# Staging the gather index on ScalarE and sharing one root and one reciprocal in a two-part graph network

## What was changed

ScalarE copies the index column of an X gather into `gstage` right behind the XR copy of the same slot, one quad ahead; GpSimd only waits for it. In the third layer the sum of squares of the layer's own tile `j` and that of the second normalisation of tile `j - 2` are put side by side in `roots`, and one Sqrt and one Reciprocal of two columns serve both. VectorE's order of the steps at the end of a tile changes with it, and ScalarE's order at the end of the layer. The square of the second normalisation writes to a PSUM bank instead of `SQ`.

```diff
+        roots = sb("roots", [P, QUAD, 3, 2], F32)
+        def y_root(j, k):
+            return roots[:, (j + 3) % QUAD, k, 0:1]
 # GpSimd
-            def stage_x(q, j):
-                nc.gpsimd.tensor_copy(gstage[:, j:j + 1], pos_read_i[:, ds(QUAD * q + j, 1)]).then_inc(x_staged, 1)
...
                 wait_alone(pool, xr_ready, n + 1)
-                stage_x(q, j)
                 wait_alone(pool, x_staged, n + 1)
 # ScalarE, split
                     nc.scalar.copy(XR[:, j, :], X[:, j, :, :].rearrange("p c k -> p (c k)")).then_inc(xr_ready, 1)
+                    if l == 0 and not is_last(q):
+                        nc.scalar.copy(gstage[:, j:j + 1], pos_read_i[:, ds(QUAD * q + QUAD + j, 1)]).then_inc(x_staged, 1)
...
+            def x1_square(l, q, j):
+                act.wait_ge(y_mean, QUAD * q + j + 1 + LAG)
+                nc.scalar.activation(banks[7][:, :], Y[:, j, :], ACT.Square, bias=ystat[:, j, 1:2],
+                                     accum_out=y_root(j, 0)).then_inc(y_squared, 1)
             def x1_root(l, q, j):
-                act.wait_ge(y_mean, QUAD * q + j + 1 + LAG)
-                nc.scalar.activation(SQ, Y[:, j, :], ACT.Square, bias=ystat[:, j, 1:2],
-                                     accum_out=ystat[:, j, 2:3]).then_inc(y_squared, 1)
                 act.wait_ge(y_squared, QUAD * q + j + 1 + LAG)
-                nc.scalar.activation(ystat[:, j, 3:4], ystat[:, j, 2:3], ACT.Sqrt,
+                nc.scalar.activation(y_root(j, 1), y_root(j, 0), ACT.Sqrt,
                                      bias=eps[:, 0:1], scale=1.0 / D).then_inc(y_std, 1)
             def back(l, q, j):
                 n = (l * NQ + q) * QUAD + j
                 act.wait_ge(hb_ready, n + 1 + HB_CREDIT)
-                if l < LA:
+                if l == LA - 1:
+                    slot = (j + 1) % QUAD
+                    nc.scalar.activation(SQ, HB[:, j % 2, :], ACT.Square,
+                                         accum_out=roots[:, slot, 0, 1:2]).then_inc(sq_ready, 1)
+                    act.wait_ge(y_squared, QUAD * q + j - 1 + LAG)
+                    act.wait_ge(sq_ready, n + 1)
+                    nc.scalar.activation(roots[:, slot, 1, :], roots[:, slot, 0, :], ACT.Sqrt,
+                                         bias=eps[:, 0:1], scale=1.0 / D).then_inc(std_ready, 1)
+                elif l < LA:
...
                 if l == LA - 1:
-                    lagged(3, l, q, j, x1_root)
+                    lagged(3, l, q, j, x1_square)
...
+            act.wait_ge(pos_ready, 1)
+            for j in range(QUAD):
+                nc.scalar.copy(gstage[:, j:j + 1], pos_read_i[:, j:j + 1]).then_inc(x_staged, 1)
             split(0, 0, 0)
+            nc.scalar.copy(gstage[:, 0:1], pos_read_i[:, QUAD:QUAD + 1]).then_inc(x_staged, 1)
...
+                if l == LA - 1:
+                    x1_square(l, NQ - 1, 1)
                 if l < L - 1:
                     back(l, NQ - 1, QUAD - 1)
                 if l == LA - 1:
-                    for j in range(QUAD):
-                        normalise_x1(l, NQ - 1, j)
-                        if j < QUAD - 1:
-                            x1_root(l, NQ - 1, j + 1)
+                    normalise_x1(l, NQ - 1, 0)
+                    for j in (2, 3):
+                        x1_square(l, NQ - 1, j)
+                        x1_root(l, NQ - 1, j)
+                        normalise_x1(l, NQ - 1, j - 1)
+                    normalise_x1(l, NQ - 1, QUAD - 1)
 # VectorE
             def reciprocal_std(l, q, j):
                 dve.wait_ge(std_ready, (l * NQ + q) * QUAD + j + 1)
-                v.reciprocal(stat[:, j % 2, 2:3], stat[:, j % 2, 1:2]).then_inc(rstd_ready, 1)
+                if l == LA - 1:
+                    slot = (j + 1) % QUAD
+                    v.reciprocal(roots[:, slot, 2, :], roots[:, slot, 1, :]).then_inc(rstd_ready, 1)
...
-                return (3, x1_reciprocal_std), (2, residual), (3, x1_scale), (1, reciprocal_std)
+                return (2, residual), (1, reciprocal_std), (3, x1_scale)
```

More of the change, by code:

```diff
@@ L57, in build_gnn @@
         banks = [ctx.enter_context(nc.psum_tensor(f"bank{i}", [P, 512], F32)) for i in range(8)]
-        N_CONSTS = 12
+        N_CONSTS = 13
         A_COUNT = 2
@@ L547, in _ @@
             nc.gpsimd.memset(pos_read_i[:, :], 0).then_inc(consts_made, 1)
-            assert N_CONSTS == 12
+            nc.gpsimd.memset(roots[:, :, :, :], 1.0).then_inc(consts_made, 1)
+            assert N_CONSTS == 13
             pool.wait_ge(first_ready, 1)
@@ L1256, in _ @@
             act.sem_inc(xr_ready, XR_CREDIT)
-            act.sem_inc(y_std, LAG)
             act.sem_inc(y_squared, LAG)
@@ L1290, in normalise_x1 @@
                 nc.scalar.activation(OUT[:, j, :], Y[:, j, :], ACT.Relu, bias=ystat[:, j, 5:6],
-                                     scale=ystat[:, j, 4:5]).then_inc(out_ready, 1)
+                                     scale=y_root(j, 2)).then_inc(out_ready, 1)
+            def x1_square(l, q, j):
+                act.wait_ge(y_mean, QUAD * q + j + 1 + LAG)
+                nc.scalar.activation(banks[7][:, :], Y[:, j, :], ACT.Square, bias=ystat[:, j, 1:2],
+                                     accum_out=y_root(j, 0)).then_inc(y_squared, 1)
             def x1_root(l, q, j):
-                act.wait_ge(y_mean, QUAD * q + j + 1 + LAG)
-                nc.scalar.activation(SQ, Y[:, j, :], ACT.Square, bias=ystat[:, j, 1:2],
-                                     accum_out=ystat[:, j, 2:3]).then_inc(y_squared, 1)
                 act.wait_ge(y_squared, QUAD * q + j + 1 + LAG)
-                nc.scalar.activation(ystat[:, j, 3:4], ystat[:, j, 2:3], ACT.Sqrt,
+                nc.scalar.activation(y_root(j, 1), y_root(j, 0), ACT.Sqrt,
                                      bias=eps[:, 0:1], scale=1.0 / D).then_inc(y_std, 1)
@@ L1780, in _ @@
             dve.sem_inc(p_added, 1)
-            for late in (rstd_ready, h_scaled, h_shifted, x1_ready, y_mean, y_rstd, y_norm):
+            for late in (rstd_ready, h_scaled, h_shifted, x1_ready, y_mean, y_norm):
                 dve.sem_inc(late, LAG)
@@ L1793, in reciprocal_std @@
                 dve.wait_ge(std_ready, (l * NQ + q) * QUAD + j + 1)
-                v.reciprocal(stat[:, j % 2, 2:3], stat[:, j % 2, 1:2]).then_inc(rstd_ready, 1)
+                if l == LA - 1:
+                    slot = (j + 1) % QUAD
+                    v.reciprocal(roots[:, slot, 2, :], roots[:, slot, 1, :]).then_inc(rstd_ready, 1)
+                else:
+                    v.reciprocal(stat[:, j % 2, 2:3], stat[:, j % 2, 1:2]).then_inc(rstd_ready, 1)
             def scale(l, q, j):
                 dve.wait_ge(rstd_ready, (l * NQ + q) * QUAD + j + 1 + LAG)
-                v.scalar_tensor_tensor(T1, HB[:, j % 2, :], stat[:, j % 2, 2:3], gain[:, l, :],
+                rstd = roots[:, (j + 1) % QUAD, 2, 1:2] if l == LA - 1 else stat[:, j % 2, 2:3]
+                v.scalar_tensor_tensor(T1, HB[:, j % 2, :], rstd, gain[:, l, :],
                                        ALU.mult, ALU.mult).then_inc(h_scaled, 1)
@@ L1825, in x1_reciprocal_std @@
             def x1_reciprocal_std(l, q, j):
-                dve.wait_ge(y_std, QUAD * q + j + 1 + LAG)
-                v.reciprocal(ystat[:, j, 4:5], ystat[:, j, 3:4]).then_inc(y_rstd, 1)
+                dve.wait_ge(y_std, j - 1)
+                v.reciprocal(y_root(j, 2), y_root(j, 1)).then_inc(y_rstd, 1)
+                dve.wait_ge(y_rstd, j - 1)
             def x1_scale(l, q, j):
-                dve.wait_ge(y_rstd, QUAD * q + j + 1 + LAG)
-                v.tensor_tensor(ystat[:, j, 5:6], ystat[:, j, 1:2], ystat[:, j, 4:5], ALU.mult).then_inc(y_norm, 1)
+                if j < 2 or not (is_last(q) and q == NQ - 1):
+                    dve.wait_ge(rstd_ready, (l * NQ + q) * QUAD + j + 3 + LAG)
+                v.tensor_tensor(ystat[:, j, 5:6], ystat[:, j, 1:2], y_root(j, 2), ALU.mult).then_inc(y_norm, 1)
             def add_bias(l, q, j):
@@ L1993, in last_tiles @@
                             reciprocal_std(l, q, j)
+                            x1_scale(l, q, 1)
                         shift_up(l, q, k)
                         residual(l, q, k)
-                        x1_reciprocal_std(l, q, k - 1)
                         x1_mean(l, q, k)
-                        x1_scale(l, q, k - 1)
-                    x1_reciprocal_std(l, q, j)
-                    x1_scale(l, q, j)
+                    for k in (j - 1, j):
+                        x1_reciprocal_std(l, q, k)
+                        x1_scale(l, q, k)
                 if l < LA:
```

## What the kernel has to compute

```python
edge_index = jnp.stack([src, dst])
h = jnp.maximum(_layernorm(x), 0.0)
x = x + _L0_gnn_ref(h, edge_index, W_l, W_r, b, ln_g, ln_b)
h = jnp.maximum(_layernorm(x), 0.0)
x = x + _L1_gnn_ref(h, Ws_self, Ws_neigh, bs, src, dst)

# _L0_gnn_ref, three times:
agg = segment_sum(x[src], tgt) * inv_cnt
h = agg @ W_l[i].T + x @ W_r[i].T + b[i]
h = relu(layernorm(h) * ln_g[i] + ln_b[i])
x = h + x_in
# _L1_gnn_ref, three times (relu not in the last):
neigh = segment_sum(h[src], dst) * inv_deg
h = h @ Ws_self[l] + neigh @ Ws_neigh[l] + bs[l]
```

## The kernel as it stood

| what | value |
|---|---|
| time, median of 3 runs | 2548.52 us (2547.8 to 2549.63) |
| the profiled execution's own time | 2552.8 us |
| its span | 2550.9 us |
| PE busy | 2291.0 us (90%) |
| VectorE busy | 1665.6 us (65%) |
| ScalarE busy | 1198.8 us (47%) |
| GpSimd busy | 1017.4 us (40%) |
| mean granted TensorE clock | 0.965 |

### One profiled run, no edit

One profiled execution on the slowest core, in us unless ns is written; L12 is line 12 of the kernel. 1 busy time (PEld: TensorE's weight loads), 2 busy tenths in 40 slices (PEclk: granted clock), 3 DMA queues, 4 the chain that ended last, 5 costly groups with the idle time before them and its releaser, 6 DMA issues.

```text
span 2550.9 us, 49011 instructions
## 1 busy us (share of the span) xinstructions
PE 2291.0 (90%) x11146; PEld 1858.1 (73%) x11147; DVE 1665.6 (65%) x3227; ACT 1198.8 (47%) x2510; POOL 1017.4 (40%) x1215
## 2 busy tenths in 40 slices
PE   3336899899999999989899899999999999999998
PEld 2235677678787887766788688888788888877786
DVE  9867787567998777888677644444444445655454
ACT  2444454445565555889777633333333333112222
POOL 0674655555643320584654310311301310464533
PEclk9857999899999999999999999999999999999999
DMA  7484664443755543999889775644755553796653
GB/s 244 174 280 153 164 172 133 112 156 104 202 164 155 145 156 96 231 292 272 219 203 236 192 203 161 154 137 132 193 169 171 141 147 120 255 294 191 175 162 107
DMA packets 215598, 456.80 MB, mean 179 GB/s; under 512 B 29919, under 2 KB 31575, under 8 KB 210402
## 3 DMA queue, kind: packets, MB, share of 16 engines
q1 hardware_dynamic: 153042, 310.02, 36.1%
q0 software_dynamic: 62480, 145.96, 25.8%
HBM read 287.44 MB, written 168.92 MB: 179 GB/s over the span
## 4 chain that ended last, share of the span: by engine, by line
PE 57%; DVE 12%; issue 11%; DMA 6%; POOL 5%; ACT 4%; POOLq 2%; DVEq 1%; ACTq 0%; SPq 0%
PE bank L1125 16%; PE bank L1127 16%; PE bank L1126 16%; PE bank L1091 5%; PE bank L1117 3%; DMA X<-h 2%; DVE work L1798 2%; DVE mvb L1446 1%; DVE work L1803 1%; DVE work L1840 1%; DVE xlo L1787 1%; POOL X L664 1%; ACT work L1296 1%; DMA nrow<-node_tab,tstage 1%; DMA X<-in_x 1%
## 5 line engine op out<-in xcount | busy, mean ns | idle before, releaser
L1267 ACT CAST xhi<-bank 128x512 fp32r<-128x512 f32 x480 | 281.6, 587 | 693.4 <-PE bank L1091 690.6
L1840 DVE TENSOR_TENSOR work<-bank,bias 128x512 f32<-128x512 f32 x480 | 331.0, 690 | 374.3 <-PE bank L1127 369.2
L1787 DVE TENSOR_TENSOR xlo<-bank,xhi 128x512 fp32r<-128x512 f32 x480 | 329.7, 687 | 192.9 <-ACT xhi L1267 192.6
L705 POOL DMA_INDIRECT G<-h,stage_i x192 | 205.5, 1070 | 619.7 <-DVE V L1901 549.1
L1125 PE MATMUL bank<-W,xhi 128*128 128x512 f32 x960 | 407.0, 424 | 20.3 <-DVE xlo L1787 20.3
L1126 PE MATMUL bank<-W,xhi 128*128 128x512 f32 x960 | 384.9, 401 | 0.0
L1127 PE MATMUL bank<-W,xlo 128*128 128x512 f32 x960 | 384.6, 401 | 0.0
L1091 PE MATMUL bank<-ident,X 128*128 128x128 f32 x1920 | 292.2, 275 | 51.4 <-DMA X<-h,gstage 19.3
L1091 PEld LDWEIGHTS bank<-ident,X 128*128 128x128 f32 x1920 | 236.3, 141 | 132.3 <-issue 46.4
L1342 ACT CAST vhi<-bank 128x512 fp32r<-128x512 f32 x192 | 112.7, 587 | 433.1 <-PE bank L1117 433.1
L1125 PE MATMUL bank<-wspare,xhi 128*128 128x512 f32 x640 | 265.4, 415 | 8.2 <-DVE xlo L1787 8.2
(11 more groups left out here) (290 smaller groups left out, 4690.8 us busy)
## 6 DMA issues: line engine op xcount, KB each, us to landing
h<-OUT SPq DMA_DIRECT2D x400, 256.0 KB
X<-h SPq DMA_DIRECT2D x400, 256.0 KB, 4.0
x<-Y SPq DMA_DIRECT2D x80, 256.0 KB
XR<-x SPq DMA_DIRECT2D x80, 256.0 KB, 2.8
X<-in_x SPq DMA_DIRECT2D x10, 1024.0 KB, 7.0
XR<-in_x SPq DMA_DIRECT2D x10, 1024.0 KB
h<-G SPq DMA_DIRECT2D x10, 1024.0 KB, 4.9
h<-OUT SPq DMA_DIRECT2D x10, 1024.0 KB, 4.8
```

What stands on the lines that cost most here:

```text
L705: pool.indirect_dma_start(out=G[:, j, :], out_offset=None, in_=H[l], in_offset=bass.IndirectOffsetOnAxis(ap=stage_i[:, j:j + 1], axis=0)). ...
L1267: nc.scalar.copy(xhi[:, j % 2, :, :].rearrange("p c k -> p (c k)"), psT[j % 2][:, :]).then_inc(xhi_ready, 1)
L1787: v.tensor_tensor(xlo[:, j % 2, :, :].rearrange("p c k -> p (c k)"), psT[j % 2][:, :], xhi[:, j % 2, :, :].bitcast(F32).rearrange("p c k - ...
L1840: v.tensor_tensor(HB[:, j % 2, :], psH[j % 2][:, :], bias[:, l, :], ALU.add).then_inc(hb_ready, 1)
```

## Expected

It took PE's gather waits behind GpSimd's order to limit the first layer, and ScalarE, VectorE and PE, with DMA near its limit, the third. 8 + 3 + 1 = 12 us off gave 2537 us, range 2522 to 2547 us.

## Measured

Change in run time: -0.76%.

| | before | after |
|---|---|---|
| time, median | 2548.16 us (2545.19 to 2549.63, 4 runs) | 2528.05 us (2527.53 to 2530.42, 4 runs) |
| the profiled execution's own time | 2552.8 us | 2527.82 us |
| its span | 2550.9 us | 2526.0 us |
| ratio, 95% interval | | 0.9924 [0.9907, 0.9942] |

A forecast was written before the change was run, and what follows sets the result against it.

The forecast's parts named there:

- GpSimd's copy to cost about 0.7 us for each of 80 tiles: First layer: moving the index copy and its extra half microsecond off GpSimd saves about 0.7 us per tile, 80 tiles.
- ScalarE's tiny copy to be free: First layer: ScalarE, at 4 and 5 tenths, gains a tiny copy behind the XR copy at no cost.
- about half of the 19.3 us that PE waits for gathers of X to come back, 8 us: First layer: a 0.7 us lead against 1.1 us average stalls recovers about half; neighbour gathers take some back, 8 us counted.
- the third layer 3 us: Third layer: a Sqrt and a Reciprocal less per tile, some 14 us over 48 light tiles, but only 3 us counted.
- DMA to hold the rest: Third layer: DMA share 0.95 to 1.09 and PE's 17.1 us of X-load waits, which shorter ScalarE work moves little.
- no longer waits for the root ahead of the residual: Third layer, VectorE: a wait dropped, counted with the saved Sqrt and Reciprocal as some 14 us over 48 light tiles.
- 1 us at the end of the third layer: Third layer's end: last normalisation loses one root and one wait ahead of the next layer's low weights, 1 us.

## Review

### Why the prediction was right in direction and range, and where it missed

The main cause: in the first layer GpSimd copied one index column for each gather of X and then stood still until its own copy was complete, 0.8 us each, 61.3 us in all over the layer (75 waits). It issues the gathers, the neighbour rows and the table lookups in one order, so all of these came late. With the copy on ScalarE the first layer went from 414.0 to 391.1 us. The kernel before with that edit alone took 0.9901 of its time (95% interval 0.9882 to 0.9919, 2526.13 for 2552.18 us), the one with the shared root and reciprocal alone 0.9996 (0.9987 to 1.0005). With a copy put back on GpSimd that no gather waits for, the first layer took 396.3 us, so about 18 of the 23 us are the wait and 5 are the copy and the wait instruction put in with it; measured from the two other kernels with the changed first layer (387.7 and 390.2 us) the latter are 6 to 9 us.

- The prediction took GpSimd's copy to cost about 0.7 us for each of 80 tiles, and ScalarE's tiny copy to be free. Right. In the changed kernel a gather starts 0.30 us after the end of the one ahead of it. ScalarE's busy time in the layer rose by about 6 us, and nothing shows a wait for it but 4.3 us, 4 times, on GpSimd.
- It took about half of the 19.3 us that PE waits for gathers of X to come back, 8 us. The wait did halve, to 9.1 us. But the term was mis-sized: the layer gained 23 us. It counted only the wait that names X. GpSimd's order also feeds the neighbour rows (PE waiting for `V` went from 9.2 to 6.4 us) and the regularity of the tiles (waiting for the low part, 7.4 to 2.5 us): with the 10.2 us of the gathers, 17.9 us of PE's idle time went. The same 1815 matmuls also took 5.0 us less, as PE ran a little more at the higher of its two clocks, 2.4 GHz. In the kernel before PE was busy for 10.2 of the 16 us from 446 us on, and the granted clock was 0.74 in the 16 us after; over the whole layer it was 0.98 in the light tiles and 0.97 in the heavy ones, and 0.99 and 0.98 after the change. The Trainium skill, "TensorE: Matmul & The Clock Gate", Part 1, section "What's actually happening", says that the clock is set by how busy PE has been recently; the trace agrees with it in these stretches.
- It gave the third layer 3 us and took DMA to hold the rest. Missed, in size and in reason. The change gained nothing there: 419.4 us before and 419.9 after, 422.3 us with the shared root and reciprocal alone, 417.9 us in a third kernel with the same steps. ScalarE's work for a light tile did shrink, and for short stretches tiles came every 3.45 us for 3.75. In the others they came every 4.07 us, slower than the 3.86 us of before. What took it back is VectorE's order, which the prediction counted as a gain ("no longer waits for the root ahead of the residual"): the reciprocal moved behind the residual, directly ahead of the product that needs it, and the small steps that had cost 0.22 us cost 0.42 to 0.50. ScalarE's next copy to XR waits for that residual (10.3 us in all, for 1.1). With the reciprocal ahead of the residual again the steps cost 0.22 us, the regular light tiles took 3.84 us each, and the 48 light tiles 201.6 us, for 204.4 us in the changed kernel and 202.3 us before. So even in that order the shared root was worth about 1 us in the light tiles; the whole third layer took 416.0 us, but single executions of one and the same third layer differ by up to 4.4 us.
- DMA was not idle in this layer: its share is about 1 around the 24th to the 36th tile, and many tiles take 4 to 6 us there in every kernel. What bounds the tiles at 3.84 us once the order is mended, ScalarE waiting 5.1 us on the residual again among it, was not taken apart. The move of the square's output from SBUF to a PSUM bank was not tried alone.
- It counted 1 us at the end of the third layer. About right: PE's last wait there, for the next layer's low part, was 7.3 us in both kernels with the old steps and 6.5 us in all four with the shared root.
- The two misses have opposite signs, 15 us too little in the first layer and 3 us too much in the third, so the 2537 us predicted against 2528 us measured looks better than the steps were; that is luck. The profiled executions also differ by 5.1 us in layers 4 to 6, whose code is the same in both; the kernels measured since had 1102.0 to 1104.5 us there, the kernel before 1103.6, so the one at 1098.5 us was a light one and the medians' 20.1 us is the number to keep.

### What to carry to other kernels

Price a wait on an engine by all that the engine feeds in order behind it, not by the one wait that names it: here 0.7 us off each of 80 gathers in GpSimd's order were worth 23 us on TensorE, while the wait for the gathers, the one that names them, fell by 10.2 us. Where an engine reads its own small result, let another engine that is already in step make it, or put a long instruction between the two. Joining two small steps into one saves an instruction, but look at what the joined step stands beside: if its user comes next, the latency that was hidden comes back.

### What the runs showed of the hardware that was not expected

- A small dependent pair on VectorE (reciprocal of 128x2, then a product of 128x1 that waits for it) starts 0.19 us apart in the third layer. Small steps that do not need the one ahead mostly start 0.07 to 0.12 us apart, though one of them, right behind such a pair, often starts 0.20 us after it. The Trainium skill, "VectorE: DVE Perf Modes", section "The DRAIN you can't avoid", finds that a semaphore costs nothing extra between copies in a chain; for steps as small as these the traces show 0.07 to 0.12 us more where one waits for the result just ahead.
- On GpSimd, a gather whose index the same engine has just copied starts 0.81 us after the copy (0.80 to 0.89 us in nearly all of 80 tiles); the same gather behind a copy that it need not wait for mostly starts 0.15 to 0.17 us after it. The Trainium skill, "GPSIMD Engine Reference", section "2.1 Instruction dispatch", asks for a wait on the producer's completion semaphore where a GpSimd instruction reads partitions that a different core of the engine wrote in the instruction ahead; 0.81 us for some 0.16 us is the price of such a wait here.
- Three kernels with the same first layer took 387.7, 390.2 and 391.1 us in it, and the two with the old one 414.0 us both times. Three with the same third layer took 417.9, 419.9 and 422.3 us in it. So differences of 3 to 4 us in a stage are within what single executions show.
